# Reordering the start of a fused retention and gated-FFN kernel: load queues, decay constants, weight splits, identity products and the branch

## The diff under test

In the prologue: the second half of the first x tile and the q/k weights are loaded by ScalarE's queue, the first half and the integer weights by SP's; the decay constants shrink from 512.5 KB to 128.5 KB (the mask and the rise are the same for each of the four blocks, read with a broadcast) and are issued, with `vo_f`, after ScalarE's first activation; batch 1's load no longer waits for the integer weights. The integer check is split around `norm_apply(0)`; ScalarE also makes a float copy of the integer weights and GpSimd, not VectorE, subtracts the high part; batch 1's normalisation moves from VectorE to GpSimd. TensorE runs 12 identity products at first instead of 6, one ahead of each transpose, and the q/k passes by `xT_hi` come ahead of the branch, those by `xT_lo` behind it. In the loop: `copy_kv` is one ScalarE operation instead of three, the state sums move from GpSimd to VectorE, and the statistics of batch b+2 move behind them.

```diff
--- before.py
+++ after.py
...
-        decay_c = sb("decay_c", [P, 2 * T + 1])
-        mask, rise, k_fall = decay_c[:, 0:T], decay_c[:, T:2 * T], decay_c[:, 2 * T:]
+        decay_c = sb("decay_c", [P, 2 * P + 1])
+        mask = decay_c[:, 0:P].unsqueeze(1).broadcast_to([P, NB, P])
+        rise = decay_c[:, P:2 * P].unsqueeze(1).broadcast_to([P, NB, P])
+        k_fall = decay_c[:, 2 * P:]
...
+        def first_half(engine, i):
+            engine.dma_start(xt[0][:, i * NB // 2:(i + 1) * NB // 2].rearrange("p n e -> p (n e)"),
+                             x_tok[0][:, HALVES[i]]).then_inc(xt0_loaded[i], 16)
...
         def _(sp):
...
-            for i, blocks in enumerate((slice(0, NB // 2), slice(NB // 2, NB))):
-                sp.dma_start(xt[0][:, blocks].rearrange("p n e -> p (n e)"),
-                             x_tok[0][:, HALVES[i]]).then_inc(xt0_loaded[i], 16)
+            first_half(sp, 0)
             for m in range(3):
                 sp.dma_start(ffn_int[:, m], ffn_w[:, m]).then_inc(ffn_loaded[m], 16)
-            sp.wait_ge(ffn_loaded[2], 16)
             load_token_major(1)
...
         def _(pool):
...
+            def low_ffn(m):
+                pool.wait_ge(ffn_hi_ready, m + 1)
+                pool.wait_ge(ffn_f_ready, m + 1)
+                nc.gpsimd.tensor_tensor(ffn_lo[:, m], ffn_f[:, m], ffn_hi[:, m].bitcast(F32),
+                                        ALU.subtract).then_inc(ffn_lo_ready, 1)
...
             rsqrt_var(0)
-            rsqrt_var(1)
+            for m in range(3):
+                low_ffn(m)
             for b in range(B):
-                if 2 <= b + 1 < B:
+                if b + 1 < B:
                     rsqrt_var(b + 1)
                     norm_apply(b + 1)
                 low_h(b, 0)
-                sum_state(b)
...
         def _(act):
+            first_half(act, 1)
             act.dma_start(qk_f[:], qk_w).then_inc(qk_loaded, 16)
-            act.dma_start(vo_f[:].rearrange("p m e -> p (m e)"), vo_w).then_inc(vo_loaded, 16)
-            act.dma_start(decay_c[:], decay).then_inc(decay_loaded, 16)
...
             def copy_kv(b):
                 act.wait_ge(kv_psum_ready, b + 1)
-                for n in range(LB):
-                    nc.scalar.mul(kv[:, n], ps_a[:, n * P:(n + 1) * P], DECAY ** (-P * n)).then_inc(kv_ready, 1)
+                nc.scalar.mul(kv[:].rearrange("p n e -> p (n e)"), ps_a[:, 0:LB * P], BLOCK_DECAY).then_inc(kv_ready, 1)
...
+            def float_ffn(m):
+                act.wait_ge(ffn_loaded[m], 16)
+                nc.scalar.copy(ffn_f[:, m], ffn_int[:, m]).then_inc(ffn_f_ready, 1)
...
             nc.scalar.activation(warm[:], ones[:], ACT.Sigmoid)
+            act.dma_start(decay_c[:], decay).then_inc(decay_loaded, 16)
+            act.dma_start(vo_f[:].rearrange("p m e -> p (m e)"), vo_w).then_inc(vo_loaded, 16)
             act.wait_ge(qk_loaded, 16)
             nc.scalar.copy(qk_hi[:].rearrange("p m e -> p (m e)"), qk_f[:, 0:2 * P]).then_inc(qk_hi_ready, 1)
+            high_ffn(0)
+            high_ffn(1)
+            float_ffn(0)
+            copy_xT(0)
+            high_ffn(2)
+            float_ffn(1)
+            float_ffn(2)
             act.wait_ge(vo_psum_ready, 1)
             nc.scalar.mul(wvo[:], ps_o[:, 0:P], 1.0 - DECAY).then_inc(wvo_ready, 1)
-            high_ffn(0)
-            high_ffn(1)
-            copy_xT(0)
-            high_ffn(2)
             sigmoid_q(0)
...
         def _(dve):
...
+            def sum_state(b):
+                dve.wait_ge(kv_ready, b + 1)
+                nc.vector.scalar_tensor_tensor(state[:, 0], kv[:, 0], BLOCK_DECAY, kv[:, 1],
+                                               ALU.mult, ALU.add).then_inc(state_ready, 1)
+                dve.wait_ge(state_ready, b * (LB - 1) + 1)
+                nc.vector.scalar_tensor_tensor(state[:, 1], state[:, 0], BLOCK_DECAY, kv[:, 2],
+                                               ALU.mult, ALU.add).then_inc(state_ready, 1)
...
+            largest_int(0)
             dve.wait_ge(qk_hi_ready, 1)
...
-            for m in range(3):
-                dve.wait_ge(ffn_loaded[m], 16)
-                nc.vector.tensor_reduce(largest[:, m:m + 1], ffn_int[:, m], mybir.AxisListType.X, ALU.max,
-                                        apply_absolute_value=True).then_inc(largest_ready, 1)
+            largest_int(1)
+            norm_apply(0)
+            largest_int(2)
             dve.wait_ge(largest_ready, 3)
             nc.vector.tensor_scalar(n_beyond[:], largest[:], EXACT, None, ALU.is_gt).then_inc(n_beyond_ready, 1)
-            norm_apply(0)
             dve.wait_ge(beyond_total_ready, 1)
             nc.vector.tensor_copy(has_lo[:], ps_a[0:1, 0:1]).then_inc(has_lo_ready, 1)
+            subtract_xT(0)
             norm_stats(1)
-            subtract_xT(0)
             norm_aggregate(1)
-            for m in range(3):
-                dve.wait_ge(ffn_hi_ready, m + 1)
-                nc.vector.tensor_tensor(ffn_lo[:, m], ffn_int[:, m], ffn_hi[:, m].bitcast(F32),
-                                        ALU.subtract).then_inc(ffn_lo_ready, 1)
-            norm_apply(1)
             dve.wait_ge(decay_loaded, 16)
             for b in range(B):
-                if b + 2 < B:
-                    norm_stats(b + 2)
...
                 gated(b, 2)
+                sum_state(b)
                 if b + 2 < B:
+                    norm_stats(b + 2)
                     norm_aggregate(b + 2)
...
         def _(pe):
...
+            def query_keys_by_high(b):
+                pe.wait_ge(xT_hi_ready, b + 1)
+                for m, bank in enumerate((ps_q, ps_k)):
+                    nc.tensor.matmul(bank[:], qk_hi[:, m], xT_hi[b % 2][:], start=True, stop=False)
+                    nc.tensor.matmul(bank[:], qk_lo[:, m], xT_hi[b % 2][:], start=False, stop=False)
+
+            def query_keys_by_low(b):
+                pe.wait_ge(xT_lo_ready, b + 1)
+                nc.tensor.matmul(ps_q[:], qk_hi[:, 0], xT_lo[b % 2][:], start=False, stop=True).then_inc(q_psum_ready, 1)
+                nc.tensor.matmul(ps_k[:], qk_hi[:, 1], xT_lo[b % 2][:], start=False, stop=True).then_inc(k_psum_ready, 1)
...
+                query_keys_by_low(0)
+                pe.wait_ge(ffn_hi_ready, 3)
+                if with_lo:
+                    pe.wait_ge(ffn_lo_ready, 3)
+                pe.wait_ge(wvo_ready, 1)
                 for b in range(B):
...
-            warm_up(6)
+            warm_up(12)
+            transpose_xn(0, between=1)
             pe.wait_ge(vo_loaded, 16)
...
-            warm_up(6)
+            warm_up(2)
             pe.wait_ge(consts_ready, 1)
             pe.wait_ge(n_beyond_ready, 1)
...
-            transpose_xn(0)
-            warm_up(3)
             pe.wait_ge(qk_lo_ready, 1)
-            queries(0)
-            keys(0)
-            pe.wait_ge(ffn_hi_ready, 3)
-            pe.wait_ge(ffn_lo_ready, 3)
-            pe.wait_ge(wvo_ready, 1)
+            query_keys_by_high(0)
             pe.wait_ge(has_lo_ready, 1)
             has = pe.value_load(has_lo[0:1, 0:1], min_val=0, max_val=P * 3)
```

More of the change, by code:

```diff
@@ L16 @@
 DECAY = 0.99
+BLOCK_DECAY = DECAY ** P
 SCALE = 1.0 / 127.0
@@ L53, in build @@
         ffn_int = sb("ffn_int", [P, 3, HID], I32)
+        ffn_f = sb("ffn_f", [P, 3, HID])
         ffn_hi = sb("ffn_hi", [P, 3, HID], F32R)
@@ L114, in build @@
         qk_lo_ready = sem("qk_lo_ready")
+        ffn_f_ready = sem("ffn_f_ready")
         ffn_hi_ready = sem("ffn_hi_ready")
@@ L204, in rsqrt_var @@
                 nc.gpsimd.tensor_tensor(var_eps[p][:], mean_var[p][:, :, 1], eps[:], ALU.add).then_inc(var_eps_ready, 1)
-                if b >= 2:
+                if b >= 1:
                     nc.gpsimd.tensor_scalar(minus_mean[p][:], mean_var[p][:, :, 0], -1.0, 0.0, ALU.mult, ALU.add)
@@ L213, in norm_apply @@
                 pool.wait_ge(rstd_ready, b + 1)
-                pool.wait_ge(z_psum_ready, b - 1)
+                if b >= 2:
+                    pool.wait_ge(z_psum_ready, b - 1)
                 for n in range(NB):
@@ L354, in masked @@
                 dve.wait_ge(att_psum_ready, b + 1)
-                nc.vector.tensor_tensor(att[:].rearrange("p n t -> p (n t)"), ps_a[:], mask,
+                nc.vector.tensor_tensor(att[:], ps_a[:].rearrange("p (n t) -> p n t", n=NB), mask,
                                         ALU.mult).then_inc(att_ready, 1)
+            def sum_state(b):
[5 more added lines that the diff above has]
+                                               ALU.mult, ALU.add).then_inc(state_ready, 1)
             def scale_z(b):
                 dve.wait_ge(z_psum_ready, b + 1)
-                nc.vector.tensor_tensor(z[:], ps_z[:], rise, ALU.mult).then_inc(z_ready, 1)
+                nc.vector.tensor_tensor(z[:].rearrange("p (n t) -> p n t", n=NB),
+                                        ps_z[:].rearrange("p (n t) -> p n t", n=NB), rise, ALU.mult).then_inc(z_ready, 1)
             def low_h(b, c):
```

(21 more changed lines are left out.)

## The computation

```python
# x: (8, 512, 128); T_BLK = 128, N_blk = 4, DECAY = 0.99, SCALE = 1/127, HIDDEN = 384
xn = layernorm(x)                                   # eps 1e-5, no affine part
# retention
v = xn @ Wv * (1.0 - DECAY)
k = sigmoid(xn @ Wk + bk);  q = sigmoid(xn @ Wq + bq)
# by blocks of 128 tokens
a = einsum('bntd,bnsd->bnts', q, k) * decays        # tril(DECAY ** (i - j))
y = einsum('bnts,bnsv->bntv', a, v)
kv_blk = einsum('bntd,bntv->bndv', k, v * decays[T_BLK - 1, :, None])
kv2 = concatenate([zeros, kv_blk[:, :-1]], axis=1)
kv = einsum('nm,bmdv->bndv', block_decays, kv2)     # tril(DECAY * (DECAY**128) ** (bi - bj))
y2 = einsum('bntd,bndv->bntv', q, kv) * decays[:, :1]
attn = (y + y2) @ Wo
# FFN with int32 weights in -127..127
h = silu(xn @ (w_gate * SCALE).T) * (xn @ (w_up * SCALE).T)
ffn = h @ (w_down * SCALE).T
out = x + attn + ffn
```

## Baseline

| | |
|---|---|
| time, median of 3 | 104.61 us (102.41 to 105.11) |
| profiled execution, its own time | 103.79 us |
| profiled execution, span | 102.0 us, mean granted TensorE clock 0.983 |
| busy: TensorE / weight load / VectorE / ScalarE / GpSimd | 93.1 / 76.1 / 68.0 / 54.2 / 57.6 us |
| chain that ended last | PE 82%, DMA 6%, DVE 4%, issue 3% |
| `ffn_int` loads (3 of 192 KB) | median 6.1 us from issue to landing |
| `decay_c` load (512.5 KB) | 6.2 us from issue to landing |

### Profiler output for the unedited kernel

One profiled execution on the slowest core, in us unless ns is written; L12 is line 12 of the kernel. 1 busy time (PEld: TensorE's weight loads), 2 busy tenths in 40 slices (PEclk: granted clock), 3 DMA queues, 4 the chain that ended last, 5 costly groups with the idle time before them and its releaser, 6 DMA issues.

```text
span 102.0 us, 1587 instructions
## 1 busy us (share of the span) xinstructions
PE 93.1 (91%) x534; PEld 76.1 (75%) x534; DVE 68.0 (67%) x164; ACT 54.2 (53%) x111; POOL 57.6 (56%) x93
## 2 busy tenths in 40 slices
PE   4862979999999999999999999999999999999970
PEld 4751638987699869986898689868987898778740
DVE  0329789965888497929792979297935793488750
ACT  1513355757376737672777268536754575547300
POOL 3040060549964996499648964896589757605400
PEclk9999759999999999999999999999999999999999
DMA  1982146000062005300440045002200140002003
GB/s 52 247 337 80 53 182 206 0 10 0 0 232 76 0 0 172 146 0 0 161 148 3 0 116 193 6 0 100 106 0 0 50 156 6 0 6 100 0 6 103
DMA packets 4617, 7.79 MB, mean 76 GB/s; under 512 B 512, under 2 KB 1664, under 8 KB 4608
## 3 DMA queue, kind: packets, MB, share of 16 engines
q1 hardware_dynamic: 4176, 6.88, 19.9%
q10 hardware_dynamic: 432, 0.79, 2.3%
HBM read 5.57 MB, written 2.10 MB: 75 GB/s over the span
## 4 chain that ended last, share of the span: by engine, by line
PE 82%; DMA 6%; DVE 4%; issue 3%; ACT 1%; SPq 1%
PE ps_a L486 7%; PE ps_o L469 7%; PE ps_z L498 6%; DMA ffn_int<-in_ffn_w 6%; PE ps_o L448 6%; PE ps_o L451 5%; PE ps_a L495 5%; PE ps_z L513 5%; PE ps_t L430 4%; PE ps_g L448 4%; PE ps_g L451 3%; PE ps_u L448 3%; PE ps_u L451 3%; PE ps_t L483 3%; PE ps_q L435 2%
## 5 line engine op out<-in xcount | busy, mean ns | idle before, releaser
L221 POOL TENSOR_TENSOR h_lo<-h,h_hi 128x512 fp32r<-128x512 f32 x22 | 28.4, 1291 | 15.0 <-ACT h_hi L268 14.9
L268 ACT CAST h_hi<-h 128x512 fp32r<-128x512 f32 x24 | 14.7, 614 | 1.1 <-DVE h L350 1.1
L360 DVE TENSOR_TENSOR z<-ps_z,decay_c 128x512 f32<-128x512 f32 x8 | 5.5, 690 | 13.6 <-PE ps_z L513 13.6
L264 ACT ACTIVATE sig_g<-ps_g 128x512 f32<-128x512 f32 x16 | 9.6, 599 | 7.2 <-PE ps_g L451 7.2
L344 DVE SCALAR_TENSOR_TENSOR silu_g<-ps_g,sig_g 128x512 f32<-128x512 f32 x16 | 11.0, 686 | 3.1 <-ACT sig_g L264 3.1
L264 ACT ACTIVATE sig_g<-ps_q 128x512 f32<-128x512 f32 x8 | 4.8, 598 | 12.4 <-PE ps_q L451 12.4
L448 PE MATMUL ps_o<-h_lo,ffn_hi 128*128 128x512 f32 (+1 forms) x24 | 11.2, 465 | 0.1
L350 DVE SCALAR_TENSOR_TENSOR h<-ps_u,silu_g 128x512 f32<-128x512 f32 x16 | 11.0, 686 | 0.3
L216 POOL TENSOR_SCALAR xn<-xt,minus_mean,rstd 128x128 f32<-128x128 f32 x24 | 10.5, 453 | 1.0 <-issue 1.0
L256 ACT ACTIVATE qT<-ps_q,qk_f 128x512 f32<-128x512 f32 x8 | 5.5, 689 | 9.3 <-PE ps_q L438 9.3
L321 DVE BATCH_NORM_STATS2 stats<-xt 128x6 f32<-128x128 f32 x32 | 7.0, 279 | 4.6 <-DMA xt<-in_x_tok 4.6
(11 more groups left out here) (85 smaller groups left out, 216.6 us busy)
## 6 DMA issues: line engine op xcount, KB each, us to landing
xf<-in_x_feat SPq DMA_DIRECT2D x8, 256.0 KB, 3.0
xt<-in_x_tok SPq DMA_DIRECT2D x7, 256.0 KB, 2.7
out_y<-y_out SPq DMA_DIRECT2D x7, 256.0 KB, 2.0
ffn_int<-in_ffn_w SPq DMA_DIRECT2D x3, 192.0 KB, 6.1
decay_c<-in_decay ACTq DMA_DIRECT2D x1, 512.5 KB, 6.2
xt<-in_x_tok SPq DMA_DIRECT2D x2, 128.0 KB, 3.1
out_y<-y_out SPq DMA_DIRECT2D x2, 128.0 KB, 2.2
qk_f<-in_qk_w ACTq DMA_DIRECT2D x1, 129.0 KB, 2.9
```

The costliest lines, as they stand in the source:

```text
L221: nc.gpsimd.tensor_tensor(h_lo[:, c], h[:, c], h_hi[:, c].bitcast(F32), ALU.subtract).then_inc(h_lo_ready[c], 1)
L264: nc.scalar.activation(sig_g[:, c], gate_bank[c][:], ACT.Sigmoid, scale=SCALE).then_inc(sig_g_ready, 1)
L268: nc.scalar.copy(h_hi[:, c], h[:, c]).then_inc(h_hi_ready, 1)
```

## On the chip

The edit saved 2.7% of the run time.

| | before | after |
|---|---|---|
| time, median of 4 | 104.86 us (102.41 to 105.91) | 100.26 us (100.03 to 100.29) |
| profiled execution | 103.79 us, span 102.0 us | 100.29 us, span 98.5 us |
| mean granted TensorE clock in it | 0.983 | 1.0 |

The change makes the kernel faster: the ratio is 0.9725, 95% interval 0.9661 to 0.979. It is nearer to 1 than the medians are, because the comparison leaves out the slowest executions of before (in seven others, on a chip of the experiments, the one at a granted clock of 1.0 took 102.11 us and those at 0.967 to 0.983 took 104.02 to 106.53).

The account below looks back on a forecast made before the run. The prediction took TensorE to bound the batch loop, and a chain of small steps the prologue. Minus 4.0 plus 0.5, about minus 3.5 us, took 104.61 to 101.1, set at 100.9 us; range 99.3 to 102.8.

Parts of the forecast that it names:

- a start with the clock down: Start of the batch loop if TensorE's clock stays low: near 12.3 us, against near 11.3 with the clock kept up.
- `xT_hi` at 8.5 us: Prologue: high part of batch 0's transposed input done at about 8.5 us instead of 11.5, 3 us earlier.
- the aggregates: Prologue, statistics of batch 0: estimated at about 4.8 us.
- the reciprocal root at 6.3: Prologue, rstd for the normalisation of batch 0: estimated at 6.3 us; in the kernel before it was ready at 6.97.
- the normalisation done at 7.5: Prologue, VectorE: normalisation done at 7.5 us, with one reduction put behind it; before, it ran from 9.35 to 10.46.
- One reading of the kernel before: Prologue of the kernel before: last integer weights land at 7.70 us, then three reductions until 9.24, then normalisation.
- The loop start: First gate product of the loop: near 11.3 us instead of 15.29, if more identity products keep the clock up.
- the branch's 0.64 us of idle TensorE: TensorE ahead of the loop: the branch's 0.64 us of issue falls between the high and low q/k passes.
- 0.5 us back: Loss of about 0.5 us: second-chunk gate waits for both sigmoids; batch 1's normalisation on GpSimd may be slightly late.
- The strongest way to slower: Loop: VectorE's state sums and statistics make TensorE wait 0.8 us in eight batches, 6.4 us: 107 us; slower 0.05.
- Minus 3.5 us: Sum of the terms: minus 4.0 at the loop start plus 0.5 back, nearly all kept by the loop.

## Looking back

### Why the prediction was right, and which steps in it missed

**The main cause.** The integer weights land 2.0 to 3.4 us earlier (the first of three blocks near 4.3 us where it had come at 7.70, the last near 6.7 where it had come near 8.7), the new order lets batch 0 use that, and TensorE keeps its clock on the way; the loop, bound by TensorE, starts 4.01 us earlier (15.29 to 11.28 us) and keeps 3.5 us of it to its end. `xT_hi`, which the first q/k passes read, came 2.26 us earlier (11.47 to 9.21); from the first pass to the first gate product 3.67 us became 1.87; of the 1.80 saved 0.53 are idle time at the branch and the rest mostly passes at the full clock. By whole executions more than half of the gain is the clock: at a granted clock of 1.0 the kernel before took 102.11 us (one execution, on a chip of the experiments), 1.9 above the changed kernel, while the medians are 4.6 apart. Loads and order together are needed:

| | old order in the prologue | new order |
|---|---|---|
| old loads | 104.74 and 104.25 us (two chips); 102.11 in the one execution at a granted clock of 1.0 | 104.48 us; 102.2 in the one at 1.0 |
| new loads | 102.64 us, all at 0.994 to 1.0 (with the new loop and 12 identity products at first) | 100.26 us, all at 0.995 to 1.0 |

With only the loads put back, the loop started at 15.30 us again. With the old loads the new order gains nothing, since the normalisation stands behind reductions of weights that aren't there yet. With the new loads and the old order 1.6 us are gained between the medians, but nothing beside the kernel before at a clock of 1.0: TensorE first waits 1.7 us for `vo_f`, which the new loads issue behind the decay constants, and at the end the low splits on VectorE hold the branch (1.51 us of TensorE). Identity products are needed too: without ten of them the changed kernel took 103.83 us. Which part of the loads did it (384 KB less of decay constants, the issue order, or the second queue) was not separated.

**What the late loads cost came in two parts, and the prediction had the second one too small.** It put a start with the clock down 1.0 us later, 12.3 instead of 11.3. With the loads put back, the one execution at a granted clock of 1.0 took 102.2 us, 1.9 above the changed kernel; the others, at 0.963 to 0.98, took 2.3 to 3.0 more than that one. In the trace of the kernel before, some 2 us behind a wait of 2.9 us for the integer check, TensorE's granted clock drops to half, 1.2 of 2.4 GHz (0.50 in every half microsecond from 12.0 to 15.0 us), and the six q/k passes are mostly spaced 0.43 us apart instead of 0.23. Its wait, and one of the passes on its chain:

```profile
PE ps_a L533 <- DVE n_beyond L385: 2.9, 1, 2.9
```

```profile
12.36 0.43 PE ps_q L436
```

That identity products keep TensorE at its full pace in the changed kernel was shown by taking out ten of them: the passes went back to 0.43 us and the span from 98.5 to 100.3, though the granted clock is on record as 1.00 there. Eight more products in the kernel before, which left a wait of 1.6 us, did not save the clock in three of four executions; how much work it takes is open.

**The step that failed: `xT_hi` at 8.5 us.** It came at 9.21. The prediction had the statistics of batch 0 (the aggregates) at 4.8 us (4.50 measured), the reciprocal root at 6.3 (6.20) and the normalisation done at 7.5; it was done at 8.13. The term mis-sized is the normalisation: 1.2 us from the reciprocal root to its end, near the 1.11 of the kernel before, while it took 1.82. Three of its four pieces took 0.33 to 0.35 us, one 1.045 us, and that one lies under GpSimd's first low split, the subtraction that makes the low part of the integer weights (6.79 to 7.79 us), which the change had moved there. With the integer checks put ahead of the normalisation, the split (6.71 to 7.71) held up their 3-column comparison instead (0.52 us for 0.17, ending at 7.72), and the normalisation behind it took 1.10 us. The Trainium skill, "SBUF — State Buffer", section "Who interferes with whom", says that GpSimd and some VectorE operations share a port pair as an exclusive lock, so that the later one stands still until the other ends; the trace agrees, with 1.045 us against 0.34. With the low passes put back ahead of the branch the split began at 6.57 us by the record, 0.06 behind a normalisation piece, and that piece still took 1.14 us; which of the two was first is not settled there. The split was not moved alone, so the 0.7 us are read from the traces: where the split overlaps the normalisation of batch 0 that took 1.71 to 1.91 us (four kernels), where it hardly does or runs elsewhere 1.10 to 1.12 (the other four).

One reading of the kernel before was wrong as well: 7.70 us is where the first block of integer weights lands, and not the last, as the prediction has it; the reductions still follow one another without a wait, so the sum does not change.

**A second step was off the other way, and covered it by luck.** The loop start was predicted at 11.3 us and came at 11.28, but from `xT_hi` on the prediction left 2.8 us and 2.07 were needed. It had the branch's 0.64 us of idle TensorE fall between the passes; 0.11 us showed there. What the 0.64 us consist of the prediction did not ask. In the kernel before TensorE waits ahead of the branch for VectorE's last low split as well, which ends at 14.18 us, 1.11 ahead of the first gate product:

```profile
12.72 1.46 DVE L394 TENSOR_TENSOR ffn_lo<-ffn_int,ffn_hi 128x384 fp32r<-128x384 int32 x3
```

With the new loads and the old order it ended 1.09 us ahead of that product (13.23 and 14.32), with eight more identity products in the kernel before 1.10. In the changed kernel the value that the branch reads was there at 9.67 us and the first pass behind the branch came 1.05 later, 10.72, although its `xT_lo` was done at 10.26. So loading the value and branching take some 1.1 us from the last operand waited for, and the idle time is what the passes in front don't cover: in the changed kernel those by `xT_hi` cover most of it. And that saving is worth nothing in the end: with the low passes back ahead of the branch the kernel took 100.25 us, against 100.26. The gate product of the second chunk waits for `kT`, and the branch time fits in beside that wait (0.3 us in the changed kernel, none there).

**What comes back.** The prediction gave 0.5 us back, for a gate product that waits for both sigmoids and for the normalisation of batch 1 on GpSimd. Measured are 4.01 less 3.5: the wait for `kT`, the second sigmoid, is 0.3 of it; TensorE did not wait for the normalisation of batch 1 on GpSimd. The strongest way to slower, state sums that hold TensorE in each batch, did not come about: it waited for them once, 0.2 us.

**The sum.** Minus 3.5 us was predicted, and the spans went from 102.0 to 98.5; that these agree to the tenth owes something to the two steps that cancel. The median fell by 4.6 us, since the executions of before at a lower clock are longer than its profiled one (103.79 us at 0.983); 100.9 was predicted and 100.26 measured.

### What to carry to other kernels

Read the prologue of a loop that is bound by one engine as a chain of its own: most of what is gained at the loop's start is kept to the end (3.5 of 4.0 us here), and the chain's first link, here the load of the integer weights, may decide what all other moves are worth. Moves on the engines and moves of loads should be tried in all four combinations, and compared at the same granted clock; near 1.0 the kernel took 102.11 us with neither, 102.2 with the moves on the engines, 102.64 with the new loads (and the new loop and 12 identity products), and 100.26 with everything. Work that is moved to an idle engine should be looked up in the timeline beside what VectorE does at that moment.

### What the runs showed of the hardware

- A GpSimd subtraction holds up VectorE: a 128x128 normalisation piece took 1.045 us instead of 0.34 under it, a 3-column comparison 0.52 instead of 0.17. In the loop the first state sum on VectorE took 0.80 us in the median, and 0.28 in the last batch, where no GpSimd subtraction ran beside it; the long ones cost TensorE nothing.
- From the last operand waited for to the first product behind a branch on a loaded value TensorE took 1.05 to 1.11 us in six kernels and 1.20 with the low passes ahead of the branch. The idle time seen was less where passes ran meanwhile (0.11, 0.39 and 0.64 us), and 1.51 us where the last operand came after them.
